# GpSimd's order of gathers and scatters in a mixture-of-experts kernel: the row gather moved ahead of the scatter

### What is the reference?

```python
def cond(x, ids, W1, b1, W2, b2, gamma, beta):       # one adapter per batch entry
    h = relu(einsum('bsh,bha->bsa', x, W1[ids]) + b1[ids][:, None])
    v = x + einsum('bsa,bah->bsh', h, W2[ids]) + b2[ids][:, None]
    n = (v - mean(v)) * rsqrt(var(v) + 1e-5)
    return n * gamma[ids][:, None] + beta[ids][:, None]

def ffn(x):                                          # x is 2048 rows of 256
    logits = x @ W_router + b_router
    weights = softmax(logits where in its top 2, else -inf)
    for e in range(8):
        y = relu(x @ W1[e] + b1[e]) @ W2[e] + b2[e]
        out += y * weights[:, e:e + 1]
    return out

return x + ffn(cond(x, ids, ...))
```

### Which lines change?

In the loop of tiles, the row gather of tile t + 4 is issued once TensorE has transposed tile t, ahead of the wait for the result of tile t; the scatter of tile t follows, and the gate gather of tile t + 4 comes last. The order is the same for all tiles. Apart from that, the low term and the store of the last batch entry are put ahead of the difference of the logits.

```diff
+            rows_lo(B - 1)
+            store_rows(B - 1)
             pool.wait_ge(largest, B)
             pool.tensor_tensor(diff, logits[:], sorted_logits[:, :, 0:1].broadcast_to([P, NT, E]), ALU.subtract).then_inc(diff_ready, 1)
-            rows_lo(B - 1)
-            store_rows(B - 1)
             pool.wait_ge(grown_ready, 1)
...
             for t in range(TILES):
+                if t + RING < TILES:
+                    pool.wait_ge(xgt_mm, t + 1)
+                    gather(t + RING)
                 pool.wait_ge(y_ready, t + 1)
-                if t >= TILES - RING - 2:
-                    scatter(t)
+                scatter(t)
                 if t + RING < TILES:
-                    gather(t + RING)
                     gather_gates(t + RING)
-                if t < TILES - RING - 2:
-                    scatter(t)
```

### What did one profiled run look like?

The page is one execution under the profiler, slowest core; times in us unless marked ns, Lnnn a source line. Parts: engine busy times, 40 slices in busy tenths (PEclk is TensorE's granted clock), DMA queues, the critical chain, the costliest instruction groups (busy, mean ns, idle before and its releaser), DMA issues.

```text
span 300.0 us, 9780 instructions
## 1 busy us (share of the span) xinstructions
PE 278.2 (93%) x3515; PEld 251.8 (84%) x3516; DVE 197.8 (66%) x368; ACT 159.6 (53%) x243; POOL 178.2 (59%) x158
## 2 busy tenths in 40 slices
PE   7999997779899999999999999999999999997970
PEld 5676687668899999999999999999999999995950
DVE  3778858837887686786786786876776555543440
ACT  3578759825666565565565565555553433432320
POOL 6033443164088778788776688776766756656232
PEclk9999979899999999999999999999999999997995
DMA  6999999958022322322323222423223233333121
GB/s 187 362 416 416 420 425 420 421 193 302 2 48 49 54 54 38 54 53 37 54 52 51 40 53 37 67 40 54 53 36 53 54 50 53 46 35 53 20 35 17
DMA packets 15422, 36.80 MB, mean 123 GB/s; under 512 B 4034, under 2 KB 10402, under 8 KB 13186
## 3 DMA queue, kind: packets, MB, share of 16 engines
q0 software_dynamic: 9376, 12.49, 24.1%
q1 hardware_dynamic: 4946, 23.73, 20.1%
q10 hardware_dynamic: 1072, 0.23, 0.4%
HBM read 29.17 MB, written 9.50 MB: 129 GB/s over the span
## 4 chain that ended last, share of the span: by engine, by line
PE 72%; DVE 9%; DMA 7%; issue 4%; ACT 3%; POOL 2%; SPq 1%; DVEq 0%; ACTq 0%; POOLq 0%
PE banks L829 32%; PE bank L853 31%; DMA xs_region<-xn_dram,gather_idx 3%; PE bank L809 3%; DMA out_rows<-row_region,scatter_idx 2%; ACT cond_region L530 2%; DVE store L913 1%; DMA cond_region<-in_c_w 1%; DVE store L889 1%; PE bank L707 1%; POOL out_rows L483 1%; PE bank L697 1%; DVE cond_region L1055 1%; PE bank L715 1%; DVE sorted_ids L931 1%
## 5 line engine op out<-in xcount | busy, mean ns | idle before, releaser
L829 PE MATMUL banks<-xs_region,store 128*128 128x128 f16 x1872 | 111.0, 219 | 0.4 <-issue 0.3
L853 PE MATMUL bank<-store 128*128 x936 | 110.1, 275 | 1.1 <-issue 1.0
L829 PEld LDWEIGHTS banks<-xs_region,store 128*128 x1872 | 107.6, 98 | 1.8 <-issue 0.8
L853 PEld LDWEIGHTS bank<-store 128*128 128x128 f16 x936 | 90.3, 99 | 12.7 <-issue 1.4
L483 POOL DMA_INDIRECT out_rows<-row_region,scatter_idx x39 | 71.2, 1826 | 26.9 <-ACT row_region L613 10.1
L1133 DVE SCALAR_TENSOR_TENSOR row_region<-banks,undo_up,b1s_sb 128x1024 f32<-128x1024 f32 x38 | 48.8, 1283 | 52.0 <-PE banks L829 52.0
L471 POOL DMA_INDIRECT xs_region<-xn_dram,gather_idx x39 | 39.1, 1003 | 47.7 <-ACT row_region L613 32.6
L476 POOL DMA_INDIRECT xs_region<-gates_dram,gather_idx x39 | 47.5, 1219 | 13.2 <-issue 11.3
L599 ACT ACTIVATE store<-row_region 128x1024 f16<-128x1024 f32 x38 | 40.2, 1057 | 26.2 <-DVE row_region L1133 26.2
L1138 DVE SCALAR_TENSOR_TENSOR store<-row_region,store 128x1024 f16<-128x1024 f32 x38 | 46.6, 1226 | 11.3 <-ACT store L599 11.3
L1109 DVE SCALAR_TENSOR_TENSOR store<-store,scale (+1 forms) x32 | 40.9, 1278 | 4.8 <-issue 3.1
(11 more groups left out here) (156 smaller groups left out, 202.1 us busy)
## 6 DMA issues: line engine op xcount, KB each, us to landing
store<-in_w SPq DMA_DIRECT2D x16, 1024.0 KB, 21.2
store<-in_x SPq DMA_DIRECT2D x8, 256.0 KB, 5.5
xn_dram<-xs_region POOLq DMA_DIRECT2D x8, 256.0 KB, 6.6
cond_region<-in_c_w SPq DMA_DIRECT2D x8, 192.5 KB, 7.0
cond_region<-in_b SPq DMA_DIRECT2D x1, 1024.0 KB, 20.1
xs_region<-xn_dram,gather_idx POOLq DMA_INDIRECT x39, 2.9
xs_region<-gates_dram,gather_idx POOLq DMA_INDIRECT x39, 2.7
out_rows<-row_region,scatter_idx POOLq DMA_INDIRECT x39, 4.0
```

Of the source, the lines that this page charges most:

```text
L829: mm = pe.matmul(ps_h[slot][:, c], weights(pair[w], w, column(c, k), P), xgt[:, slot, a, k], start=j == 0, stop=j == len(terms) - 1)
L853: mm = pe.matmul(ps_y[slot], ht[:, slot, a, c], weights(pair[w], w, W1N + c * D, D), start=c == 0 and a == HI and w == HIGH_AT, stop=c == ...
```

### How fast was the old version?

| what | value |
|---|---|
| time, median of three runs | 301.0 us |
| profiled execution: time, span | 301.75 us, 300.0 us |
| busy PE, DVE, ACT, POOL | 278.2, 197.8, 159.6, 178.2 us |
| loop on the chain of waits, one tile: up L829, down L853, transposes L809 | 2.68, 2.62, 0.22 us |
| scatters L483 | 39, mean 1826 ns on GpSimd, median 4.0 us to landing |
| row gathers L471 | 39, mean 1003 ns on GpSimd, median 2.9 us to landing |
| gate gathers L476 | 39, mean 1219 ns on GpSimd |
| granted TensorE clock, 250 to 272 us and 272 to 277 us | 1.00 and 0.66 |

### What happened to the run time?

New time over old: 0.9887, so faster.

| what | before | after |
|---|---|---|
| time, median | 301.5 us (4 runs) | 298.09 us (4 runs, 297.83 to 298.32) |
| ratio, 95% interval | | 0.9887 [0.9861, 0.9913] |
| profiled execution: time, span | 301.75, 300.0 us | 298.32, 296.6 us |
| first up matmul starts | 69.24 us | 69.30 us |
| last two tiles' down matmuls start | 284.88 us | 281.05 us |

The change makes the kernel 3.4 us faster (301.5 x 0.0113). The prediction was 4.3 us less than 301.0 us, 296.7 us in all; the range ended at 298.0. The median of the kernel before is 301.5 us with the fourth run, so 0.5 us of the distance of 1.4 us to the forecast lies in its starting point. The interval of the gain is 2.6 to 4.2 us.

A forecast was written before the change was run, and what follows sets the result against it. The prediction took TensorE, back to back at 5.52 us a tile, to bound the tile loop, with GpSimd only having to stay ahead. Its terms summed as 301.0 - 3.9 - 0.4 = 296.7 us, range 295.8 to 298.0.

The forecast's parts named there:

- The gap and the slow stretch: Tile loop, tile 33's order switch: TensorE's 1.79 us wait for a late gather and slow down matmuls behind it go, -3.88 us.
- The head: Before the first gather: VectorE's cast, freed of GpSimd's subtraction, gives back up to 0.9 us; half counted, -0.4 us.
- The end behind TensorE: After TensorE's last work: the last four scatters keep their order, so this end stays as it was.
- The rival, GpSimd falling behind: Tile loop: scatters wait for predecessors, GpSimd lags TensorE, gap returns twice; about 304.9 us; slower by over 0.5%: chance 0.02.

### Why was the prediction wrong in size and right in direction?

The main cause of the measured 3.4 us is that TensorE no longer waits for a late row gather near the end of the loop of tiles. Before, the gather of tile 37 was issued at 267.71 us, behind a scatter that had waited for its predecessor, and TensorE stood idle for 1.79 us; now there is no wait for a gather at all. From the first up matmul to the last down matmuls the profiled executions took 215.64 us before and 211.75 us after. With the new order of the loop alone the kernel took 298.1 us, as long as with the full change (298.09 us).

**The gap and the slow stretch, -3.9 us: right for the profiled execution, perhaps high as a mean.** The prediction took 3.88 us from one trace, and the two traces differ by 3.89 us in this stretch. But the sum has two parts. With the gap filled by matmuls, as long but with the clock at 1.00, the stretch took 213.96 us: the gap itself is 2.2 us, the slow clock behind it 1.7 us. Of four profiled executions in which TensorE stood idle in this place, three had the slow clock behind it (before; the same kernel with its last loop pass unrolled, 4.32 us of down matmuls at a granted clock of 0.50 to 0.65; a gap lengthened to 6.13 us, 4.64 us of down matmuls) and one had not (the head part of the change alone, gap 1.81 us, down matmuls 2.79 us). In the executions profiled without this gap, and in the one with the gap filled, the clock read 1.00 from 264 to 280 us. The prediction counted the slow clock as certain. Two of the three gaps of natural length had it, which makes a mean of 2.2 + 0.67 x 1.7 = 3.3 us; filling the gap shortened the median by 0.8 us (301.33 to 300.51), which makes 2.2 + 0.8 = 3.0 us. Both are estimates from few executions. They fit the measured 3.4 us, but its interval of 2.6 to 4.2 us holds 3.9 as well, so it isn't shown that this term was too large. The Trainium skill, page "TensorE: Matmul & The Clock Gate", section "What's actually happening", says that the clock is set by how busy the engine has recently been; the slow clock behind idle TensorE here agrees. The same section says of the clock's first rise that its moment varies from run to run of one kernel; the runs here show a variation for its fall, with 4.46 and 2.79 us of down matmuls behind gaps of 1.79 and 1.81 us.

**The head, -0.4 us: this step failed.** The prediction said that VectorE's cast would get back up to 0.9 us once GpSimd's subtraction was out of its way, and that half of it would reach the end. The first half held: the cast took 0.19 us instead of 1.14, and from the cast to the issue of the first gather it took 0.80 us less. But the first up matmul started at 69.30 us against 69.24. It needs the scaled first weights, and VectorE's part of the scaling waits both for what follows the gather and for factors made from products of all weights (the norms), the last expert's included. Before, the two came 0.14 us apart by an estimate from the traces (67.56 and 67.42 us); after, the gather's side was earlier and the norms', at 67.61 us, decided. So the term was 0.1 us at most in this pair of executions and not 0.4. The head part alone gave 301.33 us, the same as the kernel before on that chip; its interval (ratio 0.9947 to 1.0031) is too wide to tell 0.4 us from nothing, so the step is judged by the traces. With the last norm taken from weights that arrive earlier, the first up matmul moved to 68.05 us: the weight stream had been holding it. What the earlier gather is worth without that stream stays open: one execution with each order differed by 0.64 us, and casts of one order begin further apart than that from execution to execution. The prediction had named this stream and still counted half; the gain of one side of a join ends where the other side arrives. It also said that the weight loads share the queues with the gather. In the profile the weights are issued from SyncE's queue and the gathers from GpSimd's; what they share is the DMA engines, busy at 0.98 to 1.02 from 56 to 62 us in the kernel before. On the cast: the Trainium skill, page "SBUF — State Buffer", section "SBUF: two separate sides", says that a port pair shared by VectorE and GpSimd goes to one of them for a whole instruction; this trace agrees, with a cast that ended as the subtraction did and became 0.95 us shorter without it.

**The end behind TensorE, 0: right, with a scatter in the numbers.** From the start of the last downs to the last scatter it took 8.66 us before and 8.97 after. That isn't the change: four more kernels with the old order of the last scatters took 8.68, 8.78, 9.02 and 9.03 us, and three more with the new order 8.82, 8.88 and 8.91. It is how long a scatter's landing takes in one execution, and the trace before had a short one (3.53 us, after 3.84). It does explain why the two profiled spans differ by 3.4 us and not by 3.9.

**The rival, GpSimd falling behind: did not happen.** Its busy time rose from 178.2 to 185.6 us, but it still waited for results in 34.2 us (42.7 before), so it had room.

One thing that the prediction did not say proved to be needed. Taking out the old switch of order, with the gathers left behind the wait for the result, removed the gap as well (211.75 us in the loop) but gained only about 1.2 us (300.07 us, ratio 0.9961): with gathers ahead of it, the scatter of tile 34 began 2.3 us later (272.05 against 269.76 us), the scatters behind it waited for one another's landing, and the last began 11.16 us behind the start of the last downs instead of 8.97. Up to 1.3 us of that is a pause for which the trace shows no reason. The gather ahead of the wait for the result is what gives both.

So the distance of 1.4 us between 296.7 and 298.09 us has three parts: 0.5 us is the starting point (301.0 against a median of 301.5 us with one more run), 0.4 us the head, whose gain was hidden behind the norms, and 0.5 us is left for the loop, where one execution's slow clock was taken as every execution's. The last part is within the noise of the measurement.

### What carries over to other kernels?

When a queue carries both prefetches and serialised writes, issue the prefetch by the event that frees its buffer, not by the event that feeds the write: then neither the loop nor the end pays for the order. A slow clock behind a gap may be counted, but as a chance; take the gap itself as the sure part. Before counting a gain ahead of a join, read when the other side arrives there: the gain can't be larger than the distance between the two, here 0.14 us.

### What did the runs show of the hardware?

- The granted clock can fall during a wait: in a gap of 6.13 us it read 1.00 from 272 to 274 us and 0.54 from 274 to 276 us, with TensorE idle in both, and down matmuls begun at 277.15 us ran 4.64 us instead of 2.78. Gaps of 1.8 to 2.1 us in the same place were followed by 4.46, 4.32 and 2.79 us in three executions.
- It can also fall once the wait is over: in the kernel before TensorE resumed at 271.92 us and the clock still read 1.00 up to 272.50, then 0.50 from 272.75 to 276.00; with the last loop pass unrolled it resumed at 272.41 and the clock fell in the same quarter of a microsecond.
- With matmuls of no use in the gap the clock stayed at 1.00 in the one execution profiled, and the time was 0.9969 of the kernel before (0.9943 to 0.9995).
- The same GpSimd instructions change their length with their place: mean 1826 to 1615 ns for the scatters, 1003 to 1160 and 1219 to 1460 ns for the gathers, with the work unchanged. Why wasn't tried.
- The head varies by itself: the 20 matmuls that only keep TensorE busy ahead of the first up matmul took 2.35 us in seven executions, but 3.90, 4.01 and 4.47 us in three, at a granted clock down to 0.50.
